# Four neighbouring tokens a lane, four output buffers and another order at the experts' end

### What does this kernel compute?

```python
x = layernorm(x + rwkv6_attention(x))              # 2 heads of 64
x = layernorm(x + soft_routed_ffn(x))              # 8 small experts, top 2
x = layernorm(x + min_gru(x))                      # scan over the 512 tokens
x = layernorm(x + capacity_moe(x))                 # below

def capacity_moe(x):                               # N = 8192 tokens, E = 8, K = 2
    logits = xf @ Wr + br
    topv, topi = top_k(logits, 2);  gates = softmax(topv)
    sel  = one_hot(topi).sum(1)
    rank = cumsum(sel, axis=0) - sel               # place of a token in its expert's list
    keep = (sel > 0) & (rank < cap)                # cap = N * K / E = 2048
    h    = gelu(xg @ W1 + b1)                      # xg: the tokens of each expert, 128 -> 512
    out  = h @ W2 + b2                             # 512 -> 128
    final[token] += out * gate                     # the two parts of a token are summed
```

### What was edited?

Five edits. GpSimd's scatters of the experts become one loop of four turns in place of a written-out first turn, a loop and a written-out last turn. Rows of tile g-2 are turned back between the second and the third up group of tile g, instead of behind the transpose of tile g+1, and VectorE gates them at the start of its turn. The last stage has four output buffers instead of two. A lane holds four neighbouring tokens (token 4 * p + c) from the GRU's sum on: the sum is written in permuted order, the rank's matmuls count accordingly, and the output of a row is stored with 2 KB in a lane that are contiguous in DRAM, where there were four pieces of 512 bytes. The count of newly chosen tokens (`newly`) is reduced in the choice, before the ranking matmul, which now reads it; it was reduced behind that matmul.

```diff
--- before.py
+++ after.py
@@ -35,6 +35,7 @@
 LEVELS = 6
 TILE = 512
 DEEP = 4
+OUTS = 4
 EPS = 1e-5
 BIG = 1.0e30
 
@@ -234,7 +235,7 @@
 
             " w_loaded0 w_loaded1 w_high_ready w_split_ready act_high_ready tile_high_ready slots_loaded0 slots_loaded1 slot_t_ps slot_t_ready up_ps act_ready act_split_ready down_ps down_t_ready out_rows_ps exp_out_ready exp_stored0 exp_stored1"
             " parts_loaded0 parts_loaded1 parts_loaded2 parts_loaded3 pair_sum_ready comb_ready bn_ready mean_ready last_var_ready"
-            " last_rstd_ready shift_ready y_out_ready out_stored0 out_stored1")
+            " last_rstd_ready shift_ready y_out_ready out_stored0 out_stored1 out_stored2 out_stored3")
 
 
         buffers.pop().close()
@@ -265,7 +266,7 @@
         pair_sum = sb("pair_sum", [P, 2, SUB * P])
         shift = sb("shift", [P, DEEP, SUB])
         y_rows = sb("y_rows", [P, DEEP, SUB, P])
-        y_out = sb("y_out", [P, 2, SUB, P])
+        y_out = sb("y_out", [P, OUTS, SUB, P])
         bn = sb("bn", [P, SUB, 6])
         mean_var = sb("mean_var", [P, DEEP, SUB, 2])
         last_var, last_rstd = sb("last_var", [P, DEEP, SUB]), sb("last_rstd", [P, DEEP, SUB])
@@ -275,7 +276,7 @@
         up_banks, down_bank, back_bank, turn_banks = (wkv0, wkv1, ffn0, ffn1), tail, gru_bank, (mix0, mix1)
         w_loaded, slots_loaded, exp_stored = (sem["w_loaded0"], sem["w_loaded1"]), (sem["slots_loaded0"], sem["slots_loaded1"]), (sem["exp_stored0"], sem["exp_stored1"])
         parts_loaded = [sem["parts_loaded%d" % n] for n in range(DEEP)]
-        out_stored = (sem["out_stored0"], sem["out_stored1"])
+        out_stored = [sem["out_stored%d" % n] for n in range(OUTS)]
 
         def past(eng, signal, value):
 
@@ -362,14 +363,14 @@
                         pe.wait_ge(sem["w_split_ready"], pair * 2 + s + 1)
                     pe.wait_ge(sem["slot_t_ready"], g + 1)
                     for m in range(KT):
+                        if m == 2 and not (first and u <= 1):
+                            turn_back(g - 2, b)
                         past(pe, sem["act_ready"], (g - 1) * KT + m + 1)
                         mm(up_banks[m][:, :], w1_of(w_high, s, m), tile_high[:, b, :], start=True, stop=False)
                         mm(up_banks[m][:, :], w1_of(w_high, s, m), tile_low[:, b, :], start=False, stop=False)
                         mm(up_banks[m][:, :], w1_of(w_low, s, m), tile_high[:, b, :], start=False, stop=True).then_inc(sem["up_ps"], 1)
                     if not (final and u == tiles_turn - 1):
                         transpose_tile(g + 1, 1 - b)
-                    if not (first and u <= 1):
-                        turn_back(g - 2, b)
                     if not (first and u == 0):
                         down(g - 1, 1 - b, (u - 1) // tiles_per % 2)
 
@@ -449,12 +450,12 @@
             def turn(pair, first, final):
                 for u in range(tiles_turn):
                     g, b = pair * tiles_turn + u, u % 2
+                    if not (first and u <= 1):
+                        gated_rows(g - 2, b, (u - 2) % tiles_turn)
                     low(g, b, 0)
                     low(g, b, 1)
                     if not (final and u == tiles_turn - 1):
                         take_tile(g + 1, 1 - b, (u + 1) % tiles_turn)
-                    if not (first and u <= 1):
-                        gated_rows(g - 2, b, (u - 2) % tiles_turn)
                     low(g, b, 2)
                     low(g, b, 3)
                     if u == 2:
@@ -473,7 +474,7 @@
 
             pool.wait_ge(sem["zeroed_parts"], 16 * B)
 
-            def turn(pair, first, final):
+            def turn(pair):
                 for u in range(tiles_turn):
                     g, b = pair * tiles_turn + u, u % 2
                     pool.wait_ge(sem["exp_out_ready"], g + 1)
@@ -483,7 +484,8 @@
                             parts, bass.IndirectOffsetOnAxis(ap=tile_dest[:, u, r:r + 1], axis=0), tile_out[:, b, r, :], None,
                             bounds_check=B * P * 2 * SUB - 1, oob_is_err=False).then_inc(exp_stored[b], 16)
 
-            turns(pool, E1 // 2, turn)
+            with pool.Fori(0, E1 // 2) as pair:
+                turn(pair)
 
 
         def last_sp(sp):
@@ -555,19 +557,19 @@
         def last_act(act):
             def turn(quad, first, final):
                 for n in range(DEEP):
-                    row, s = quad * DEEP + n, n % 2
+                    row, s = quad * DEEP + n, n % OUTS
                     act.wait_ge(sem["shift_ready"], row + 1)
-                    past(act, out_stored[s], (quad * 2 + n // 2) * 16)
+                    past(act, out_stored[s], quad * (DEEP // OUTS) * 16)
                     for c in range(SUB):
                         ins = nc.scalar.activation(y_out[:, s, c, :], y_rows[:, n, c, :], ACT.Identity,
                                                    scale=last_rstd[:, n, c:c + 1], bias=shift[:, n, c:c + 1])
                     ins.then_inc(sem["y_out_ready"], 1)
                     act.wait_ge(sem["y_out_ready"], row + 1)
-                    act.dma_start(out[row].rearrange("(c p) n -> p c n", p=P), y_out[:, s, :, :]).then_inc(out_stored[s], 16)
+                    act.dma_start(out[row].rearrange("(p c) n -> p c n", c=SUB), y_out[:, s, :, :]).then_inc(out_stored[s], 16)
 
             turns(act, B // DEEP, turn)
-            for s in range(2):
-                act.wait_ge(out_stored[s], 16 * (B // 2))
+            for s in range(OUTS):
+                act.wait_ge(out_stored[s], 16 * (B // OUTS))
 
         block = ctx.enter_context(nc.Block())
 
@@ -879,12 +881,12 @@
                     pe.wait_ge(sem["normed_ready"], j + 1)
                     columns(few, E1, gru_y, c_route[:, P:P + E1]).then_inc(sem["logits_ps"], 1)
                 if step == 9:
-                    pe.wait_ge(sem["chosen_ready"], j + 2)
+                    pe.wait_ge(sem["newly_ready"], j + 1)
                     past(pe, sem["seen_ready"], j)
                     picks = chosen[:, 1, :, :].rearrange("p c e -> p (c e)")
-                    mm(few, p("upper"), picks, start=True, stop=False)
+                    mm(few, p("upper"), newly[:, :].unsqueeze(1).to_broadcast([P, SUB, E1]), start=True, stop=False)
                     for c in range(1, SUB):
-                        mm(few[:, c * E1:], p("ones"), picks[:, 0:(SUB - c) * E1], start=False, stop=False)
+                        mm(few[:, c * E1:], p("ident"), picks[:, 0:(SUB - c) * E1], start=False, stop=False)
                     mm(few, p("ones"), seen[:, :].unsqueeze(1).to_broadcast([P, SUB, E1]),
                        start=False, stop=True).then_inc(sem["rank_ps"], 1)
 
@@ -1250,7 +1252,9 @@
                 if step == 3:
                     dve.wait_ge(sem["hidden_ready"], j + 1)
                     dve.wait_ge(sem["logits_ps"], j)
-                    stt(gru_y[:, :], hidden[:, :], 0.25, x2[:, :], ALU.mult, ALU.add).then_inc(sem["gru_y_ready"], 1)
+                    apart_by = "p (q c) -> p q c"
+                    stt(gru_y[:, :].rearrange("p (c q) -> p q c", c=SUB), hidden[:, :].rearrange(apart_by, c=SUB), 0.25,
+                        x2[:, :].rearrange(apart_by, c=SUB), ALU.mult, ALU.add).then_inc(sem["gru_y_ready"], 1)
                 if step == 5:
                     dve.wait_ge(sem["ln3_ms_ready"], SUB * j + SUB)
                     ts(ln3_var[:, :], ln3_ms[:, :], EPS, None, ALU.add).then_inc(sem["ln3_var_ready"], 1)
@@ -1279,8 +1283,6 @@
                     for n in range(2):
                         ts(x3_rows[:, n, :, P + 1], lead[:, 1, :], 0.5 - n, 0.5, ALU.mult, ALU.add).then_inc(sem["gate_col_ready"], 1)
                     dve.wait_ge(sem["rank_ps"], j + 1)
-                    v.tensor_reduce(newly[:, :], chosen[:, 1, :, :].rearrange("p c e -> p e c"), AX_X, ALU.add).then_inc(sem["newly_ready"], 1)
-                    dve.wait_ge(sem["newly_ready"], j + 1)
                     tt(seen[:, :], seen[:, :], newly[:, :], ALU.add).then_inc(sem["seen_ready"], 1)
 
             def pick(step, j):
@@ -1317,6 +1319,9 @@
                         if n == 0:
                             link(stt(flat(rest), flat(hot[:, 0, :, :, :]), -BIG, flat(scores), ALU.mult, ALU.add))
                     tt(flat(chosen), flat(hot[:, 0, :, :, :]), flat(hot[:, 1, :, :, :]), ALU.add).then_inc(sem["chosen_ready"], 1)
+                    if half.stop == 2:
+                        dve.wait_ge(sem["chosen_ready"], j + 2)
+                        v.tensor_reduce(newly[:, :], chosen[:, 1, :, :].rearrange("p c e -> p e c"), AX_X, ALU.add).then_inc(sem["newly_ready"], 1)
                     if half.start == 0:
                         tt(apart[:, :, :], hot[:, 0, 0, :, :], hot[:, 1, 0, :, :], ALU.subtract).then_inc(sem["pick_step"], 1)
```

### What did one profiled run look like?

The page is one execution under the profiler, slowest core; times in us unless marked ns, Lnnn a source line. Parts: engine busy times, 40 slices in busy tenths (PEclk is TensorE's granted clock), DMA queues, the critical chain, the costliest instruction groups (busy, mean ns, idle before and its releaser), DMA issues. The chain is left out here.

```text
span 1225.8 us, 23364 instructions
## 1 busy us (share of the span) xinstructions
PE 933.8 (76%) x7952; PEld 620.3 (51%) x7952; DVE 784.8 (64%) x2141; ACT 563.8 (46%) x1436; POOL 602.1 (49%) x500
## 2 busy tenths in 40 slices
PE   4677888888888888888888888877543999999600
PEld 2344545555554555554555455554322888888400
DVE  4536756767777775676777777653422777777465
ACT  0233344453544534344354453432222888888435
POOL 0214145374563644537356364462432466666676
PEclk9988979999999897999999989996555999999855
DMA  9920001101011010101101101010001232333175
GB/s 200 176 38 36 27 10 44 34 29 39 13 43 34 26 43 9 43 23 37 37 15 43 34 26 42 1 58 6 6 8 41 78 88 87 93 99 103 43 241 175
DMA packets 48466, 68.20 MB, mean 56 GB/s; under 512 B 6390, under 2 KB 31296, under 8 KB 48288
## 3 DMA queue, kind: packets, MB, share of 16 engines
q1 hardware_dynamic: 31776, 48.40, 16.1%
q0 software_dynamic: 8192, 14.97, 3.8%
q10 hardware_dynamic: 8448, 4.20, 1.1%
HBM read 31.49 MB, written 38.01 MB: 57 GB/s over the span
## 5 line engine op out<-in xcount | busy, mean ns | idle before, releaser
L1334 POOL TENSOR_TENSOR ln_rstd<-ln_var,powers 128x4 f32<-128x4 f32 x48 | 49.0, 1021 | 275.9 <-DVE ln_var L1233 210.4
L482 POOL DMA_INDIRECT parts<-tile_out,tile_dest x128 | 137.4, 1073 | 95.6 <-issue 64.7
L1383 POOL DMA_INDIRECT slots_in<-x_rows,slot_scatter x128 | 133.0, 1039 | 50.3 <-issue 50.3
L1136 DVE COPY_PREDICATED att<-mask,wkv_banks 128x512 f32<-128x512 uint32 x112 | 81.1, 724 | 101.0 <-PE wkv_banks L757 100.9
L1340 POOL TENSOR_TENSOR mixed<-mixed,x_in 128x512 f32<-128x512 f32 x80 | 91.9, 1157 | 66.1 <-DVE mixed L1096 65.8
L436 DVE TENSOR_TENSOR act_low<-act_h,act_high 128x512 fp32r<-128x512 f32 x128 | 85.4, 688 | 54.5 <-ACT act_high L386 54.5
L757 PE MATMUL wkv_banks<-recep,key 64*64 64x64 f32 x3072 | 68.9, 229 | 34.4 <-DVE key L1126 29.3
L1334 POOL TENSOR_TENSOR rc<-rc_sq,powers 128x32 f32<-128x32 f32 x16 | 86.7, 5420 | 9.9 <-DVE rc_sq L1190 9.9
L757 PEld LDWEIGHTS wkv_banks<-recep,key 64*64 64x64 f32 x3072 | 56.0, 138 | 60.5 <-issue 58.4
L386 ACT CAST act_high<-act_h 128x512 fp32r<-128x512 f32 x128 | 76.0, 623 | 0.0
L715 PE MATMUL mix<-lora,lora_bz 128*128 128x512 f32 x128 | 73.3, 659 | 2.2 <-ACT lora L898 2.2
(11 more groups left out here) (270 smaller groups left out, 2607.4 us busy)
## 6 DMA issues: line engine op xcount, KB each, us to landing
slots_in<-empty_slot SPq DMA_DIRECT2D x8, 1040.0 KB, 21.7
tile_in<-slots_in SPq DMA_DIRECT2D x32, 260.0 KB, 2.7
parts<-no_output SPq DMA_DIRECT2D x16, 512.0 KB, 3.7
part_in<-parts SPq DMA_DIRECT2D x16, 512.0 KB, 4.6
expert_par<-experts SPq DMA_DIRECT2D x8, 514.5 KB, 4.4
x_in<-x_t SPq DMA_DIRECT2D x16, 256.0 KB, 2.6
x_res<-x_t SPq DMA_DIRECT2D x16, 256.0 KB, 2.9
out_dram<-y_out ACTq DMA_DIRECT2D x16, 256.0 KB, 2.9
```

The lines of the kernel that those rows point to most:

```text
L482: nc.gpsimd.indirect_dma_start(parts, bass.IndirectOffsetOnAxis(ap=tile_dest[:, u, r:r + 1], axis=0), tile_out[:, b, r, :], None, bounds_c ...
L1136: v.copy_predicated(att[:, :, :, :], mask[:, step, :].unsqueeze(1).unsqueeze(1).to_broadcast([P, HEADS, SUB, 64]), by_head).then_inc(sem[" ...
L1334: return g.tensor_tensor(out, in_, powers[:, which, 0:n], ALU.pow)
L1383: g.indirect_dma_start(slots_in, bass.IndirectOffsetOnAxis(ap=slot_scatter[:, n * SUB + c:n * SUB + c + 1], axis=0), x3_rows[:, n, c, :], ...
```

### How fast was the old version?

| | us |
|---|---|
| median of 3 runs | 1239.43 |
| lowest and highest run | 1227.13 and 1280.03 |
| profiled execution, from first to last instruction (span) | 1225.8 |
| granted TensorE clock, mean of the span (share of full speed) | 0.890 |
| first stage (to about 950 us): PE busy in its first 850 us | 685.24 |
| experts' stage, 950 to 1150 us: PE busy | 197.56 |
| last 56 us: DVE, ACT, POOL busy | 38.15, 26.35, 38.84 |

### What was expected?

TensorE was taken to bound the expert tiles, VectorE and GpSimd the last stage, the choice the ranking matmul. 3 + 5.5 - 4 = 4.5 us gained gave 1235 from the median, 1221 from the profile; predicted 1230 us, range 1213 to 1248.

### Faster or slower?

Run time went up by 2.5%.

| | before | after |
|---|---|---|
| median, us | 1236.12 (6 runs) | 1254.45 (6 runs) |
| lowest and highest | 1227.13 and 1280.03 | 1246.85 and 1260.14 |
| profiled execution, span | 1225.8 | 1247.9 |
| TensorE's granted clock, mean of the span | 0.890 | 0.868 |

The ratio is 1.0254 with a 95% interval of 1.0182 to 1.0326: the kernel became slower, by about 2.5%. One sentence is needed to read it: the kernel before takes either 1227 to 1245 us or 1271 to 1280 us (17 of 34 runs each), the ratio compares the change with the former alone, and the changed kernel, at 1247 to 1260 us in all six runs, lies between the two.

What follows compares the result with a forecast made beforehand.

Steps and rivals of the forecast that it cites:

- The late edits: Experts' tail and last stage: 3 us gained in the one and 5.5 us in the other.
- 3 us from the experts' tail: End of the expert stage: scatters trailing TensorE's last matmul end earlier, by 3 us.
- 5.5 us from the last stage: Last stage: four buffers and one 2 KB run a lane remove VectorE's 3.2 us wait and ScalarE's 2.3 us lag.
- The tail's reason: Experts' tail: GpSimd's 2.08 us is the peeled last turn's code; earlier turning back starts scatters about 1.5 us sooner.
- The price of the first stage's edits: First stage, ahead of the ranking matmul: the count's reduction and semaphore cost 0.25 us for each of 16 rows, 4 us.
- The strongest way to the other side: Path to the router: strided sum takes four times 0.69 us, 33 us more, 1264 us; slower by over 2% had 0.07.

### Why was the prediction wrong?

The main cause of the loss is TensorE's clock in the first stage. In a typical row of the changed kernel TensorE idled 2.06 us ahead of the ranking matmul, and behind it the granted clock was 0.52; in a typical row of the kernel before it was 1.00 there. The same stretch of matmuls took 10.22 us instead of 6.29. Rows followed each other after 54.6 us instead of some 50, and the experts began 29.6 us later. Shown by an experiment: six more matmuls a row in that wait, about 1.5 us of work that nobody reads, brought the changed kernel from 1254 to 1225 us, with the clock from 300 to 800 us at 0.94 instead of 0.87.

The Trainium skill's page "TensorE: Matmul & The Clock Gate", section "HAM oscillation — how this bites in real kernels", describes a matmul kernel in which TensorE waits for data in every pass of a loop and starts every next pass at the lower clock. The traces agree in this: half clock stood behind the wait in every long row, and behind none of these waits from 300 to 800 us once they were filled.

Point by point:

- *The late edits* (scatters as one loop, rows turned back earlier, four output buffers, the store's form). The prediction took 3 us from the experts' tail and 5.5 us from the last stage. The tail became 3.9 us shorter and the last stage 4.1 us: with the tiles 0.5 us longer, that is 7.5 us from the first tile on, against 8.5 forecast; the sum came close partly because one term was too small and the other too large. With the six matmuls in both kernels, the late edits, with the store in its old form, gave 10.9 us by medians and 7.1 from the first tile on. Their mechanism held in the last stage, where both waits on buffers vanished; what stayed is 0.9 of the 2.3 us by which ScalarE's last row lagged VectorE's last shift, a lag that the 5.5 us had counted as gone. The four buffers did nearly all of it: with the store still in four pieces of 512 bytes the last stage took 55.6 us, with one piece of 2 KB 55.1.
- *The tail's reason* was half wrong. GpSimd's pause of 2.08 us was taken for code of the written-out last turn; with one loop it is still there, 2.29 us. The trace puts the gain down to rows that are turned back earlier: VectorE no longer waited 3.48 us for a scatter to land. No run has the earlier turning back without the loop, so this is argued and not shown.
- *The price of the first stage's edits*, put at 4 us for the count ahead of the ranking (0.25 us in each of 16 rows) and at nothing for the strided sum, is the step that failed. It was a term added up at a fixed clock: that the work behind an idle stretch on TensorE can run at half clock was not in the sum, though the profile of before already had half-speed slices at the end of the first stage, from about 830 us on. This is where most of the 29.6 us went. The size of the delays themselves missed by little: the strided write takes 1.05 us instead of 0.69, yet with the clock held the two delays together cost 6.5 us by the profiles (2 to 11.5 by the medians and ratios), and next to nothing in the steady rows.
- *The strongest way to the other side*, a strided write of the GRU's sum at four times its 0.69 us and 33 us more in all, had the place right, and its 1264 us lies near the measured time by luck: the write takes 1.54 times as long, 5.9 us in all, and the rest is the clock.

At a held clock the change is worth about nothing, 1225.36 against 1224.82 us with the extra matmuls in both kernels: the late gain and the two delays cancel. The 29 us by which the extra matmuls shorten the changed kernel are the clock's.

What stays open is what sends a row into one length or the other. With the strided sum alone left in place the kernel took 1268 us and with the count alone 1260, in four runs each, so taking one away gained nothing. But with both taken away it took 1211 to 1276 us, and single long rows of some 56 us stand in its trace and in that of the kernel before, so long rows come without the delays. The delays make the long rows the rule; that they are their only trigger is not shown.

The length of the wait is not the trigger by itself. Where the matmuls ahead of it ran at full clock, the wait was 1.82 us in the kernel before, 1.83 with the strided sum alone and 2.06 to 2.08 with the count. Three rows of before with 1.82 to 1.83 us kept full clock behind the wait, nine rows with the strided sum and as long a wait fell to half, and with the count alone one row of 2.08 us kept it. The 0.87 us of many rows of before comes from the clock: the value projection ahead of the wait ran at half clock (1.91 us against 1.16), and TensorE came to the wait later. So most of the difference between 0.87 and 2.06 us is a consequence of the clock, and 0.24 us of it the count. Filling the wait cuts that circle, which may be why it could decide and the removal of one delay could not.

### What carries over to other kernels?

Where TensorE sets the pace of a software pipeline and its granted clock changes within a row, as here, a few tenths of a microsecond on a wait of that engine can't be priced at face value: look at the granted clock behind that wait, row by row, and at the distance between rows. Compare a wait only with waits that TensorE reached at the same clock. Keep small reductions and strided writes off the path into such a wait, and test a suspected clock by filling the wait with work that nobody reads. Gains in a late stage are real but stay small beside a per-row loss in the stage that takes three quarters of the span.

### What did the runs show of the hardware?

- A write on VectorE of 512 four-byte elements a lane, each 512 bytes from the one before within groups of four, took 1054 ns against 685 ns in order, with the inputs read in order both times. The Trainium skill's page "SBUF — State Buffer", section "Door 1: The DMA port swizzle (why `[64,N]` ≈ `[32,N]`)", says that consecutive accesses within one 16-byte line run at full bandwidth and that each crossing to another line costs extra; the trace agrees in direction, with 0.72 ns more an element (369 ns over 512).
- Rows settled into a few distances: 49.8 to 50.7 us, 54.6 to 54.8 us, and 51.0 to 51.3 us with the wait filled, held over many rows and returned to in different kernels. In one execution, with the sum in order, rows of the same instructions went from 54.6 us to 49.9 and 50.7 us, and three rows later back to 54 us and more.
- A wait of 2.08 us on TensorE was followed by full clock in one row of that execution and by half clock in the rows before it (a pair of matmuls in 1.13 us against 2.07). Matmuls that nobody reads, 1.5 us a row in that wait, kept full clock behind it in every row from 300 to 800 us.
- GpSimd paused 2.1 to 2.3 us at the second scatter of one late tile both with a written-out last turn and with a single loop, so the written-out turn isn't its cause; what is was not looked for.
